# Expert weights split pair by pair, the stage's order lists rewritten, and an attention stage with its norm inside, its causal mask on TensorE and its work spread over the slots

## The chip, the cores and the metric

One core of a Trainium2 chip runs the whole program. The metric is the time of one execution on the device, in microseconds (us). Engines by their short names: PE is TensorE (PEld its weight loads), DVE is VectorE, ACT is ScalarE, POOL is GpSimd, SP is SyncE, which here only issues DMAs.

## The reference, cut to what matters

Input: 2048 tokens (batch 4, sequence 512) of width 256, and four residual steps, each on a layer norm of x:

```python
x = x + attn_a(layernorm(x))     # gated delta rule, 32 value heads; not touched by the change
x = x + ffn(layernorm(x))        # experts
x = x + attn_b(layernorm(x))     # causal attention, 16 heads of 16
x = x + ffn(layernorm(x))        # the same experts again

def ffn(x):                      # E = 64 experts of inner width 64, 8 chosen per token
    logits = x @ gate_w.T; topv, topi = top_k(logits, 8)
    W = zeros(N, E).at[rows, topi].set(softmax(topv))
    gate, up = split(einsum('nh,eih->nei', x, gu_w))
    out = einsum('nei,ehi->nh', silu(gate) * up * W[:, :, None], dp_w)
    return out + sigmoid(x @ sh_gate1_w.T) * shared_expert(x)

def attn_b(x):
    q, k, v = heads(x @ wq.T + bq), heads(x @ wk.T + bk), heads(x @ wv.T + bv)
    s = where(causal, q @ k.T / 4, -inf)
    return merge(softmax(s) @ v) @ wo.T + bo
```

## The kernel before, in words

The stages run one after another, with a barrier between them: `attn_a`, `ffn` (tag f0), `attn_b`, `ffn` (tag f1), `store`. x stays in SBUF as 16 tiles of 128 tokens. Products that need full precision are done in three passes (`three_pass`, L228): each operand is held as a high part of type fp32r and a low part, the rest; high times high, high times low and low times high are summed.

**The expert stage (`ffn`, L1194).** Work is a list of 132 units (`unit_stream`). A unit is one pair of experts (or the shared expert, group -1) on one block of 512 tokens. The 32 pairs are in 8 groups of 4; after a mixed start (units 0 to 19, group 0 and the four shared units, as the four blocks become ready) each group runs over its four blocks, 16 units. For a unit PE does `up` (12 matmuls of 512 columns into two banks), ACT a tanh (L1481), DVE three products a1, a2, a3 (L1564, L1569, L1577; the third multiplies by routing weights that DMAs bring from `held`), ACT the high part `ih` (L1442), POOL the low part `il` (L1522), and PE, two units later (LAG = 2), `down` (12 matmuls of 256 columns, L1403). The weights of a group come by two DMAs to `gur` and `dpr` (one copy of each); `split_group` then makes the high parts on ACT (L1436, 2048 elements a partition; L1437, 1024) and the low parts on POOL (L1491), once a group, three units into the group before it (for group 1: at unit 12). `guh`, `gul`, `dph`, `dpl` have two copies.

At the start of the stage each engine follows a list written out by hand (`PE_ORDER`, `VECTOR_ORDER`, `SCALAR_ORDER`, `POOL_ORDER`, `SYNC_ORDER`): T is the turn of a pair of normalized tiles by PE, h and l its high and low parts, s/r/x statistics, rstd and normalization of a block, L the router's logits, t their copy to SBUF with the shared gate, B their turn back, c and d the two halves of the routing on DVE with the exponentials e on ACT between, W and w the turn of the weights and their copy, and U0, U1, ... the units. L, B, W and T4 to T7 all use one PSUM bank, `spare`, in the order of the list (`spare_free`). Each engine runs its list in order and waits where an input is missing.

**The attention stage (`attn_b`, L1621).** First `norm_transpose` normalizes and turns all 16 tiles, in a block of its own; beside it SP loads the weights, then ACT (behind the turned tiles) makes their high parts and POOL the low parts. A second block runs 16 units (4 batches x 4 groups of 4 heads) over 21 slots. In slot s PE projects q and k of unit s, makes the scores of unit s-1 and the turned scores of unit s-2, and values, row sums and outputs of units s-2 and s-3. Each slot has 8 iterations i, one for each query or key tile and pair of heads; scores and turned scores of 512, 512, 384, 384, 256, 256, 128, 128 columns, four matmuls in the four row groups of the array (32 rows each) per iteration:

```python
own = sbank[:, :, t * P:(t + 1) * P]                                   # L1919, DVE: the diagonal block
nc.vector.tensor_tensor(own, own, causal..., ALU.add)                  # L1921
nc.vector.tensor_reduce(nm[...], sbank[:, :, 0:span_of(i)], op=max)    # L1926
```

`sbank` (two PSUM banks) is single: the scores of iteration i+1 wait for the maxima `mx` of iteration i. `tbank` is single too: turned scores of i+1 wait for the exponentials of i (ACT, L1858). `project_q`, `maxima` and `values(.., 2)` stand between iteration 7 and iteration 0 of the next slot, and DVE's `qm` (L1914) too, for which the turned scores of iteration 0 wait. POOL clears the masked half of the diagonal blocks of `pt` (L1895). Each fourth slot also holds `project_v` (two halves), each fourth `project` (the output product, two halves, L1798).

## Time and profile before

| what | us |
|---|---|
| three runs, median (lowest, highest) | 4491.38 (4481.29, 4501.97) |
| profiled execution | 4482.72 |
| its span, first to last instruction | 4481.0 |
| attention a and loading | to 2713.5 |
| experts, first time | 2713.5 to 3366 |
| attention b | 3366 to 3821 |
| experts, second time | 3821 to 4473 |

The page's engine rows read: PE 3915.5 us busy (87% of the span), DVE 3110.9 (69%), POOL 2209.0 (49%), ACT 1897.1 (42%). PE is the busiest, but a busy PE here includes matmuls that wait in the array, so what bounds a stage is read from who waits for whom in it. The row PEclk of the page, in tenths of full speed over 40 slices, is 9 or 8 nearly everywhere and 7 around the change from attention b to the second expert stage.

### The profile page before, as it was taken

Reading aid. Unit: us, or ns where it says so; the run is one execution under the profiler, and the core shown is the slowest. Engines: PE = TensorE matmul, PEld = TensorE weight load, DVE = VectorE, ACT = ScalarE, POOL = GpSimd, SP = SyncE. Lnnn points to the kernel's source line nnn. Section 1 sums busy time; section 2 is a strip of 40 time slices with the busy share of each in tenths; the row PEclk is TensorE's granted clock in tenths of the full one; section 3 lists DMA queues with packets and bytes.
Section 4 is the critical chain, followed back from the end, with each engine's and each line's share of the span. In section 5 each row is a group of like instructions: output and inputs, shape, how many; then the busy total and the mean of one; then the engine's idle time right before and its main releaser. Section 6 shows DMA issues by size and latency. Waiting matters only on the chain. (4 is left out here: it accounts for less than half of the span.)

```text
span 4481.0 us, 113320 instructions
## 1 busy us (share of the span) xinstructions
PE 3915.5 (87%) x44278; PEld 3150.5 (70%) x44278; DVE 3110.9 (69%) x5419; ACT 1897.1 (42%) x4462; POOL 2209.0 (49%) x2483
## 2 busy tenths in 40 slices
PE   4889889889888988998988986999995888699999
PEld 3677777777777777777777764788883444588887
DVE  3778888878878888778877775655554553556565
ACT  2555555555555555555555542232221332222232
POOL 0566666666666666666666662434432111244342
PEclk8899999999999999999999998999996997799999
DMA  1000000000000000000000002222210000222321
GB/s 44 2 11 12 2 12 11 2 12 12 7 7 11 12 2 12 11 2 12 12 2 11 2 2 63 86 76 88 73 50 20 1 1 1 69 86 74 89 74 62
DMA packets 61293, 127.53 MB, mean 28 GB/s; under 512 B 12376, under 2 KB 17368, under 8 KB 58592
## 3 DMA queue, kind: packets, MB, share of 16 engines
q1 hardware_dynamic: 60768, 120.29, 8.8%
q8 instruction: 359, 5.88, 0.6%
q14 instruction: 166, 1.36, 0.1%
HBM read 117.09 MB, written 3.16 MB: 27 GB/s over the span
## 5 line engine op out<-in xcount | busy, mean ns | idle before, releaser
L1522 POOL TENSOR_TENSOR f_il<-f_a,f_ih 128x512 fp32r<-128x512 f32 x264 | 342.0, 1297 | 787.4 <-ACT f_ih L1442 787.4
L835 DVE SCALAR_TENSOR_TENSOR a_bank<-d_raw,d_tabk,a_bank 128x512 f32<-128x512 f32 x768 | 567.8, 746 | 36.8 <-ACT a_bank L738 18.6
L1481 ACT ACTIVATE f_th<-f_bank 128x512 f32<-128x512 f32 x264 | 157.8, 598 | 804.3 <-PE f_bank L228 804.3
L1564 DVE SCALAR_TENSOR_TENSOR f_a<-f_th,f_bank 128x512 f32<-128x512 f32 x264 | 181.3, 687 | 402.7 <-ACT f_th L1481 402.7
L228 PE MATMUL f_bank<-f_xh,f_guh 128*128 128x512 f32 x1024 | 415.9, 406 | 0.0
L228 PE MATMUL f_bank<-f_xl,f_guh 128*128 128x512 f32 x1024 | 412.2, 403 | 0.0
L228 PE MATMUL f_bank<-f_xh,f_gul 128*128 128x512 f32 x1024 | 409.8, 400 | 0.0
L730 ACT ACTIVATE d_raw<-a_bank 128x512 f32<-128x512 f32 x256 | 153.2, 598 | 475.5 <-PE a_bank L228 470.9
L1403 PE MATMUL f_bank<-f_dph,f_ih 128*128 128x256 f32 x1024 | 292.1, 285 | 29.6 <-POOL f_il L1522 29.6
L1403 PE MATMUL f_bank<-f_dph,f_il 128*128 128x256 f32 x1024 | 292.7, 286 | 0.0
L1403 PE MATMUL f_bank<-f_dpl,f_ih 128*128 128x256 f32 x1024 | 292.4, 286 | 0.0
L228 PE MATMUL a_bank<-a_xh,a_wh 128*128 128x512 f32 x512 | 250.1, 489 | 29.0 <-DVE d_kq L850 17.7
L1010 POOL TENSOR_TENSOR d_gd<-cf,d_tabk 128x512 fp32r<-128x512 f32 x256 | 275.1, 1095 | 0.0
L1577 DVE TENSOR_TENSOR f_a<-f_a,f_wb 128x512 f32<-128x512 f32 x256 | 243.2, 950 | 40.4 <-POOL f_il L1522 15.2
L720 PE MATMUL a_bank<-a_wo,d_rn 128*128 128x256 f32 x1024 | 248.8, 386 | 1.9 <-ACT d_rn L819 1.7
L746 ACT ACTIVATE d_th<-a_bank 128x512 f32<-128x512 f32 x256 | 152.9, 597 | 229.6 <-DVE a_bank L835 225.3
L228 PEld LDWEIGHTS f_bank<-f_xh,f_gul 128*128 128x128 f32 x1024 | 197.0, 192 | 49.8
L1403 PEld LDWEIGHTS f_bank<-f_dph,f_ih 128*128 128x128 f32 x1024 | 196.8, 192 | 47.2 <-POOL f_il L1522 36.1
L228 PEld LDWEIGHTS f_bank<-f_xh,f_guh 128*128 128x128 f32 x1024 | 199.2, 195 | 37.6 <-issue 0.4
L228 PEld LDWEIGHTS f_bank<-f_xl,f_guh 128*128 128x128 f32 x1024 | 198.7, 194 | 36.9
L1017 POOL TENSOR_TENSOR d_gm<-d_et,d_tabk 128x512 f32<-128x512 f32 x128 | 134.1, 1048 | 173.6 <-ACT d_et L779 172.4
L1046 POOL TENSOR_TENSOR d_d<-d_d,d_tabk 128x512 f32<-128x512 f32 x128 | 133.1, 1040 | 162.4 <-DVE d_d L949 162.4
(304 smaller groups left out, 11632.4 us busy)
## 6 DMA issues: line engine op xcount, KB each, us to landing
f_wb<-f_held SPq DMA_DIRECT2D x512, 128.0 KB, 3.0
f_gur<-in_gu SPq DMA_DIRECT2D x16, 1024.0 KB, 6.2
a_wr<-in_w SPq DMA_DIRECT2D x16, 768.0 KB, 4.4
f_dpr<-in_dp SPq DMA_DIRECT2D x16, 512.0 KB, 7.8
a_wor<-in_wout SPq DMA_DIRECT2D x16, 256.0 KB, 4.6
x<-in_x SPq DMA_DIRECT2D x1, 2048.0 KB, 8.3
f_wb<-f_held SPq DMA_DIRECT2D x8, 256.0 KB, 4.2
out_x<-x SPq DMA_DIRECT2D x1, 2048.0 KB, 7.5
```

The lines of the kernel that those rows point to most:

```text
L228: m = nc.tensor.matmul(out, a, b, start=first and n == 0, stop=last and n == 3 * len(parts) - 1)
L720: m = nc.tensor.matmul(cbank[h][:, j * HID:(j + 1) * HID], gt[:, 2 * (HB * h + j) + v, :], wo[:, s.par, v, :], start=v == 0, stop=v == RAT ...
L730: nc.scalar.activation(raw[:, blk, :, TAPS - 1:], b3(pb(name)), ACT.Copy).then_inc(M["raw_ready"].handle, 1)
L746: nc.scalar.activation(th[:, blk % 2, :, :], b3(pb(list(USE)[blk])), ACT.Tanh, scale=0.5).then_inc(M["tanh_ready"].handle, 1)
L835: m = nc.vector.scalar_tensor_tensor(y, raw[:, blk, :, j - 1:j - 1 + P], tap(s.par, blk, j - 1), y, ALU.mult, ALU.add)
L1010: m = nc.gpsimd.tensor_tensor(gd[:, j, :, :], tile_of(core.incl, HU), wide(fact(s.par, s.c, which, HU * h, HU * h + HU), HU), ALU.mult)
L1017: nc.gpsimd.tensor_tensor(gm[:, hs(h), :], et[:, hs(h), :], wide(fact(s.par, s.c, NBETA, HU * h, HU * h + HU), HU), ALU.mult).then_inc(M[" ...
L1403: m = nc.tensor.matmul(bank[6 + j // 2][:, j % 2 * HID:(j % 2 + 1) * HID], a[:, g, cols], b, start=u.first and j % 2 == 0 and n == 0, stop ...
L1481: nc.scalar.activation(th[:, u.n % 2, :], bank[u.n % 2][:, :], ACT.Tanh, scale=0.5).then_inc(M["th"].handle, 1)
L1522: nc.gpsimd.tensor_tensor(il[:, u.n % 3, :], a3[:, u.n % 2, :], ih[:, u.n % 3, :].bitcast(F32), ALU.subtract).then_inc(M["il"].handle, 1)
L1564: nc.vector.scalar_tensor_tensor(a1[:, two, :], th[:, two, :], 1.0, bank[two][:, :], ALU.add, ALU.mult).then_inc(M["a1"].handle, 1)
L1577: m = nc.vector.tensor_tensor(a3[:, two, :], a2[:, two, :], wb[:, n % RINGW, :], ALU.mult)
```

## The change

It touches `ffn` and `attn_b` and nothing in attention a.

**Expert stage.** `split_group` becomes `split_pair`: the same work in four pieces (512 and 256 elements a partition) for the four pairs of a group, one piece at each of four following units; waits and marks go by pairs. A second bank, `turnb`, takes W and T4 to T7; `spare` keeps L and B. All five order lists are new. The three-deep ring of `ih`/`il` keeps its depth.

```diff
-        spare = bank[4]
+        spare, turnb = bank[4], bank[5]
+        split_at = {first_of[g - 1] + (9 if g == 1 else LAG + 1) + p: (g, p) for g in range(1, GROUPS) for p in range(GPAIRS)}
-        PE_ORDER = """T0 T1 L0 T2 T3 B0 U0 L1 B1 U1 W0 U2 T4 T5 L2 U3 B2 W1 U4 U5 T6 T7 L3 B3 U6 U7 W2 U8 U9 U10 U11 W3"""
-        VECTOR_ORDER = """s0 s1 x0 l0 l1 x1 c0 l2 l3 s2 d0 U0 x2 c1 U1 d1 U2 l4 l5 U3 s3 c2 U4 x3 d2 U5 l6 l7 U6 c3 U7 d3"""
-        SCALAR_ORDER = """hs h0 h1 t0 h2 h3 hg e0 t1 U0 U1 w0 e1 U2 h4 h5 t2 U3 w1 U4 e2 U5 h6 h7 t3 U6 U7 w2 e3 U8 U9 U10 U11 w3"""
-        POOL_ORDER = """r0 ls r1 lg r2 U0 U1 U2 r3"""
+        PE_ORDER = """T0 T1 T2 L0 B0 T3 U0 L1 W0 B1 U1 T4 T5 U2 W1 L2 U3 T6 U4 T7 U5 B2 L3 U6 B3 W2 U7 U8 U9 W3"""
+        VECTOR_ORDER = """s0 x0 s1 l0 x1 l1 s2 c0 l2 l3 U0 d0 s3 c1 x2 l4 U1 l5 d1 U2 x3 U3 l6 U4 U5 l7 c2 d2 U6 c3 U7 d3"""
+        SCALAR_ORDER = """h0 h1 g0 hs g1 t0 e0 h2 h3 U0 t1 g2 w0 g3 h4 U1 e1 h5 U2 U3 w1 h6 t2 U4 h7 U5 e2 t3 U6 e3 U7 U8 U9
+            w2 U10 w3"""
+        POOL_ORDER = """r0 r1 ls g0 r2 r3 U0 g1 g2 U1 U2 g3"""
-        SYNC_ORDER = """t0 g1 t1 U0 U1 w0 U2 t2 U3 U4 U5 w1 t3 U6 U7 U8 U9 U10 U11 w2 U12 U13 U14 U15 w3"""
+        SYNC_ORDER = """t0 U0 t1 U1 w0 U2 U3 U4 t2 U5 U6 g1 w1 U7 U8 U9 w2 U10 t3 U11 w3"""
-                def split_group(g):
+                def split_pair(g, p):
                     act.wait_ge(ld_group, 32 * (g + 1))
                     if g >= 2:
-                        M["dn"].wait(act, last_of[g - 2])
-                    nc.scalar.activation(guh[:, g % 2], gur[:, :, :, :], ACT.Copy).then_inc(M["g_hi"].handle, 1)
-                    nc.scalar.activation(dph[:, g % 2], dpr[:, :, :], ACT.Copy).then_inc(M["g_hi"].handle, 1)
+                        M["dn"].wait(act, last_of[g - 2] - (GPAIRS - 1 - p))
+                    nc.scalar.activation(guh[:, g % 2, :, :, cols_of(p)], gur[:, :, :, cols_of(p)], ACT.Copy
+                                         ).then_inc(M["g_hi"].handle, 1)
+                    nc.scalar.activation(dph[:, g % 2, p, :], dpr[:, p, :], ACT.Copy).then_inc(M["g_hi"].handle, 1)
...
                         u = units[int(k)]
-                        for g in range(1, GROUPS):
-                            if u.n == first_of[g - 1] + (10 if g == 1 else LAG + 1):
-                                split_group(g)
+                        if u.n in split_at:
+                            split_pair(*split_at[u.n])
```

On POOL a piece stands directly ahead of the unit's own `il`, as the whole did. In the new lists g0 to g3 are the pieces of group 0; the item `ls` is POOL's low parts of the small weights, `hs` ACT's high parts.

**Attention stage.** `norm_transpose` is no longer called. The loads and the split of the weights stand at the head of the one block; only two pairs of tiles (batch 0) are normalized and turned ahead of slot 0, and each of the other six pairs is measured (i = 1), normalized (i = 4), turned (i = 5, PE) and split (i = 5 ACT, i = 6 DVE) in slots 1, 2, 5, 6, 9 and 10. The bias of the output is added to x one batch at a time. The mask:

```diff
+                def mask(n, i):
+                    t = CHUNKS - 1 - i // 2
+                    for j in range(PAIR):
+                        m = nc.tensor.matmul(sbank[:, j, t * P:(t + 1) * P], core.ident_b, causal_b[:, :], start=False, stop=True)
+                    m.then_inc(S["s_mm"], 1)
...
                         for j in range(PAIR):
                             if a:
-                                m = nc.tensor.matmul(*a[j], start=True, stop=True)
-                                if j == PAIR - 1:
-                                    m.then_inc(S["s_mm"], 1)
+                                nc.tensor.matmul(*a[j], start=True, stop=False)
...
+                        if a:
+                            mask(s - 1, i)
...
-                            own = sbank[:, :, t * P:(t + 1) * P]
-                            nc.vector.tensor_tensor(own, own, causal[:, :].unsqueeze(1).broadcast_to([P, PAIR, P]), ALU.add
-                                                    ).then_inc(S["masked"], 1)
-                            dve.wait_ge(S["masked"], ITER * n + i + 1)
```

The turned scores of a unit run two iterations later (`LATE = 2`: iterations 2 to 7 of slot s+2 and 0, 1 of slot s+3), on PE and on ACT, so that scores of 384 columns share an iteration with turned scores of 512, and so on. PE's other work of a slot is placed so, with i the iteration behind whose mask it stands:

| i | before | after |
|---|---|---|
| ahead of 0 | q, maxima, values 2 | nothing |
| 0 | k | maxima, values 2 |
| 1 | values 3 | q |
| 2 | v half 0 or output half 0 | values 3, output half 0 |
| 3 | sums, v half 1 | k |
| 4 | values 0 | sums |
| 5 | spread, output half 1 | values 0, v half 0, turn of a pair, output half 1 |
| 6 | values 1 | spread |
| 7 | nothing | values 1, v half 1 |

ACT's and DVE's counterparts move with them; `qm` on DVE stands behind the maxima of iteration 0.

## Rows read from the trace of the kernel before

**Rows 1.** Stretch, length, busy us (instructions) PE, PEld, DVE, ACT, POOL; granted clock; DMA share, GB/s.
```profile
2713.50:2850.00 136.50, 97.23 (x452) 77.83 (x453) 80.90 (x192) 40.36 (x66) 41.80 (x30) 0.82 0.25 71
2850.00:3366.00 516.00, 502.79 (x2805) 434.43 (x2804) 304.69 (x408) 146.80 (x245) 198.06 (x129) 0.98 0.24 76
3418.00:3776.00 358.00, 287.69 (x2083) 156.14 (x2082) 189.99 (x316) 111.64 (x164) 56.74 (x133) 0.88 0.00 1
3776.00:3821.00 45.00, 36.87 (x148) 21.07 (x148) 4.68 (x9) 6.99 (x11) 4.87 (x11) 0.58 0.00 1
```

**Rows 2.** ACT in order of time, first expert stage: the tanh of units 16, 25, 26, 131.
```profile
2850.73 0.60 ACT L1481 ACTIVATE f_th<-f_bank 128x512 f32<-128x512 f32 x1 [3.12 <-PE f_bank L228]
...
2888.83 0.60 ACT L1481 ACTIVATE f_th<-f_bank 128x512 f32<-128x512 f32 x1 [3.12 <-PE f_bank L228]
...
2896.65 0.60 ACT L1481 ACTIVATE f_th<-f_bank 128x512 f32<-128x512 f32 x1 [6.70 <-PE f_bank L228]
...
3357.47 0.60 ACT L1481 ACTIVATE f_th<-f_bank 128x512 f32<-128x512 f32 x1 [3.12 <-PE f_bank L228]
```

**Rows 3.** Waits from 2850 to 3366 (us in total, times, longest).
```profile
PEld f_bank L1403 <- POOL f_il L1522: 14.3, 7, 2.2
```

**Rows 4.** POOL's groups by form, both expert stages.
```profile
L1522 POOL TENSOR_TENSOR f_il<-f_a,f_ih 128x512 fp32r<-128x512 f32 x264 | 342.0, 1297 | 787.4 <-ACT f_ih L1442 787.4
L1491 POOL TENSOR_TENSOR f_gul<-f_gur,f_guh 128x2048 fp32r<-128x2048 f32 x16 | 79.7, 4981 | 15.9 <-ACT f_guh L1436 15.9
...
L1491 POOL TENSOR_TENSOR f_swl<-f_sw,f_swh 128x512 fp32r<-128x512 f32 x2 | 2.5, 1268 | 0.1
...
L1491 POOL TENSOR_TENSOR f_dwl<-f_dw,f_dwh 128x256 fp32r<-128x256 f32 x2 | 1.5, 759 | 0.0
```

**Rows 5.** DVE at the group boundary, in order of time.
```profile
2892.03 1.67 DVE L1577 TENSOR_TENSOR f_a<-f_a,f_wb 128x512 f32<-128x512 f32 x1 [1.10 <-POOL f_il L1522]
```

**Rows 6.** PE at the start of the first expert stage: the turn W0.
```profile
2747.02 1.03 PE L1367 MATMUL f_bank<-cf,f_ex 128*64 128x128 f32 x4 [9.67 <-DVE f_lg L1531]
```

**Rows 7.** ACT there: the tanh of unit 10.
```profile
2819.79 0.60 ACT L1481 ACTIVATE f_th<-f_bank 128x512 f32<-128x512 f32 x1 [3.12 <-PE f_bank L228]
```

**Rows 8.** POOL at the head of attention b, in order of time.
```profile
3393.88 4.50 POOL L1680 TENSOR_TENSOR b_wql<-b_wr,b_wqh 128x2048 fp32r<-128x2048 f32 x1 [14.59 <-ACT b_wqh L1669]
```

**Rows 9.** PE there: the first projection of q.
```profile
3400.10 0.76 PE L228 MATMUL b_pbank<-b_xh,b_wqh 128*128 128x512 f32 x1 [8.73 <-PEq L159]
```

**Rows 10.** DVE in one slot: iterations 0, 1, 7 and the next 0.
```profile
3576.36 0.43 DVE L1921 TENSOR_TENSOR b_sbank<-b_sbank,b_causal 128x256 f32<-128x256 f32 x1 [1.44 <-PE b_sbank L1814]
3576.82 1.23 DVE L1926 TENSOR_REDUCE b_nm<-b_sbank 128x2 f32<-128x1024 f32 x1
3579.30 0.43 DVE L1921 TENSOR_TENSOR b_sbank<-b_sbank,b_causal 128x256 f32<-128x256 f32 x1 [1.25 <-PE b_sbank L1814]
...
3593.06 0.43 DVE L1921 TENSOR_TENSOR b_sbank<-b_sbank,b_causal 128x256 f32<-128x256 f32 x1 [0.61 <-PE b_sbank L1814]
...
3597.20 0.43 DVE L1921 TENSOR_TENSOR b_sbank<-b_sbank,b_causal 128x256 f32<-128x256 f32 x1 [1.44 <-PE b_sbank L1814]
```

**Rows 11.** PE around the same slot's head: projection, maxima, scores, next projection.
```profile
3572.09 0.50 PE L228 MATMUL b_pbank<-b_xh,b_wqh 128*128 128x512 f32 x1
...
3573.59 0.60 PE L1753 MATMUL b_mbank<-cf,b_nm 128*128 128x128 f32 x4
...
3575.18 0.66 PE L1814 MATMUL b_sbank<-b_k,b_q 32*128 32x512 f32 x1 [0.42 <-DVE b_qm L1914]
...
3576.24 0.50 PE L228 MATMUL b_pbank<-b_xh,b_wqh 128*128 128x512 f32 x1
```

**Rows 12.** PE's output product, grouped by form.
```profile
L1798 PE MATMUL b_ybank<-b_wo,b_ot 128*128 128x256 f32 x128 | 32.4, 411 | 1.7 <-DVE x L1905 0.9 <-DVE b_ot L1954 0.8
```

**Rows 13.** PE in attention a: 16-bit matmuls of 128 columns in a row.
```profile
156.09 0.22 PE L652 MATMUL a_bank<-d_tt,d_bh 128*128 128x128 f16 x1
156.15 0.22 PE L654 MATMUL a_bank<-d_tt,d_bl 128*128 128x128 f16 x1
```

More of the change, by code:

```diff
@@ L1207, in ffn @@
         LAG = 2
+        IRING = LAG + 1
         units = unit_stream()
@@ L1376, in up @@
                     else:
-                        M["g_lo"].wait(pe, u.group, 1)
+                        M["g_lo"].wait(pe, u.group, 2 * u.pair + 1)
                     w = slice(u.pair * P, (u.pair + 1) * P)
@@ L1392, in down @@
                     else:
-                        M["g_lo"].wait(pe, u.group, 2)
+                        M["g_lo"].wait(pe, u.group, 2 * u.pair + 2)
                     if u.n == 0:
@@ L1691, in attn_b, with _, turn @@
         span_of = lambda i: SPAN[i // 2]
-        SLOTS = UNITS_B + 5
+        SLOTS, LATE = UNITS_B + 5, 2
         LAST_V = lambda b: 2 * (b + 1)
+        pair_at = {NGRP * (g // 2 - 1) + 1 + g % 2: g for g in range(2, TILES // 2)}
+        turn_bank = lambda g: mbank if g == 1 else pbank
+        pair_cols = lambda a, g: a[:, :, g * 2 * P:(g + 1) * 2 * P].rearrange("p k (t n) -> p t k n", t=2)
+        turned4 = lambda b_: b_[:, :].rearrange("p (t k n) -> p t k n", t=2, k=KT)
         with nc.Block() as block:
+            @block.sync
+            def _(sp):
+                loads(sp)
             @block.tensor
             def _(pe):
+                def turn(g):
+                    pe.wait_ge(S["norm"], 2 * (g + 1))
+                    if g >= 2:
+                        pe.wait_ge(S["k_ev"], NGRP * (g // 2 - 1) + 1 + g % 2 + 1)
+                    for j in range(2):
+                        for kk in range(KT):
+                            m = nc.tensor.transpose(turn_bank(g)[:, (j * KT + kk) * P:(j * KT + kk + 1) * P],
+                                                    xn[:, g % 2, j, kk * P:(kk + 1) * P], core.ident)
+                    m.then_inc(S["turn"], 1)
                 def project_q(n):
@@ L1699, in project_q @@
                     tok = slice(b * SEQ, (b + 1) * SEQ)
+                    pe.wait_ge(s_lo, 6)
+                    pe.wait_ge(S["x_lo"], 2 + sum(at < n for at in pair_at))
                     if n:
@@ L1871, in _, with power, bias @@
                             nc.scalar.activation(raw[:, n % 2, :], obank[:, :], ACT.Copy).then_inc(S["o_ev"], 1)
+                        if i == 3 and s < UNITS_B:
+                            act.wait_ge(S["k_mm"], s + 1)
+                            if s >= R3:
+                                act.wait_ge(S["t_mm"], ITER * (s - R3 + 1))
+                            nc.scalar.activation(k[:, s % R3, :], pbank[:, :], ACT.Identity,
+                                                 bias=bqk[:, NGRP + s % NGRP:NGRP + s % NGRP + 1]).then_inc(S["k_ev"], 1)
+                        if i == 5 and s in pair_at:
+                            high(pair_at[s])
             @block.gpsimd
             def _(pool):
-                for b in range(BATCH):
+                def power(g):
+                    t = slice(2 * g, 2 * g + 2)
+                    pool.wait_ge(S["mean"], 2 * g + 2)
+                    nc.gpsimd.tensor_scalar(rstd[:, t], mv[:, t, 1], LN_EPS, None, ALU.add).then_inc(S["eps"], 1)
+                    pool.wait_ge(S["eps"], g + 1)
+                    nc.gpsimd.tensor_tensor(rstd[:, t], rstd[:, t], core.consts[:, 0:2], ALU.pow).then_inc(S["rstd"], 1)
+                def bias(b):
+                    pool.wait_ge(S["norm"], CHUNKS * (b + 1))
                     nc.gpsimd.tensor_tensor(core.x[:, CHUNKS * b:CHUNKS * (b + 1), :], core.x[:, CHUNKS * b:CHUNKS * (b + 1), :],
@@ L1890, in _ @@
                         c, p = i // 2, 1 - i % 2
-                        if n and i == 4:
+                        if i == 1 and n + 2 in pair_at:
+                            power(pair_at[n + 2])
+                        if i == 0 and n % NGRP == 2 and n // NGRP + 1 < BATCH:
+                            bias(n // NGRP + 1)
+                        if n and i == 3:
                             widen(n - 1)
@@ L1927, in _ @@
                                                     axis=AX.X, op=ALU.max, negate=True).then_inc(S["mx"], 1)
-                        if i in (2, 3) and s % NGRP == 0 and s < UNITS_B:
-                            b, half = s // NGRP, i - 2
+                        if i == 0 and 2 <= s < UNITS_B + 2:
+                            n = s - 2
+                            dve.wait_ge(S["n_mm"], n + 1)
+                            if n >= 2:
+                                dve.wait_ge(S["t_mm"], ITER * (n - 1))
+                            nc.vector.tensor_tensor(qm[:, n % 2, :], mbank[:, :], q[:, n % R3, :], ALU.add
+                                                    ).then_inc(S["shifted"], 1)
+                        if i == 1 and s in pair_at:
+                            measure(pair_at[s])
+                        if i == 4 and s in pair_at:
+                            normalize(pair_at[s])
+                        if i == 6 and s in pair_at:
+                            low(pair_at[s])
+                        if i in (5, 7) and s % NGRP == 0 and s < UNITS_B:
+                            b, half = s // NGRP, (i - 5) // 2
                             dve.wait_ge(S["v_mm"], 2 * b + half + 1)
```

177 lines of the change are left out of this document (103 added, 74 removed).

## The prediction

> **What bounds the kernel now.** I read the stages first: busy time and clock by stretch, then who waits for whom in each, then the instructions in order of time around the waits.
>
> Expert stage, steady part: PE is busy for 502.8 of 516.0 us [rows 1], so it is the bound. The tanh of units 16 and 25 start 38.10 us apart, 4.233 us a unit, and nothing but PE ends ACT's waits. At a change of group the pace breaks: unit 26 comes 7.82 us after unit 25 [rows 2]. PE then waits for POOL's low part `il`, 14.3 us in 7 places [rows 3], because POOL works on the whole of the next group's low parts (4.98 us, and half as much again for the down weights) ahead of `il` [rows 4]. Over the 115 intervals to unit 131 the stage takes 506.7 us where 115 x 4.233 = 486.8 would do: 20 us over six changes of group, 3.3 each. Some 2 of the 3.3 are the wait, the rest a drop of the granted clock to half behind it (mean 0.98 in the stretch).
>
> Expert stage, start: PE works 97.2 of 136.5 us, at a mean clock of 0.82 [rows 1]. It is latency of the routing chain: the turn W0 comes only 33.5 us into the stage [rows 6], and unit 10's tanh at 106.3 [rows 7]. From there to unit 16 it takes 30.9 us for six units, 5.5 more than the pace, mostly the first split of a group.
>
> Attention b: to the first q projection 34.1 us pass [rows 9]. POOL's low parts wait 14.6 us for ACT, which does the high parts of the weights behind all turned tiles [rows 8]. In the loop, 358 us for 16 slots, PE is busy 288 at a clock of 0.88 and DVE 190 [rows 1]: neither is full, they hand one buffer to and fro. One turn of the wheel at 512 columns is 2.94 us: mask 0.43 and its gap 0.03, maxima 1.23, then 1.25 until the next scores are there [rows 10]. Between iterations 7 and 0 stand 4.14 us, as q, maxima, a values product and `qm` all come ahead of the scores.
>
> **The change part by part.** Sums are against the profiled execution, 4482.7 us; the median of the runs is 8.7 above it, and I add that at the end.
>
> *1. Groups split by pairs.* A piece costs POOL 1.27 + 0.76 = 2.03 us (same shapes, [rows 4]), and stands between two `il` of 1.30. POOL's unit becomes 3.3 of 4.23 us, so it fits; PE's wait goes, and with it the clock drop behind it. On ACT a piece is a quarter of each copy, well within its idle 3.1 us a unit [rows 2]. The DMA of the next group still starts after the last piece, some six units before SP asks for it. Removed: 20 us at six changes, twice, as the second stage is as long as the first: -39. For the first change of group (units 10 to 16) 5 of the 5.5 us: -10 in both. If the cover fails, a piece delays `il` by up to 2.0 us, but `down` uses it about 3 us later, so little reaches PE.
>
> What speaks against it: DVE's product with the routing weights, L1577, takes 1.67 us and waits 1.10 more beside POOL's long work [rows 5]: two inputs in SBUF, and POOL reading SBUF too. 28 pieces a stage instead of 7 wholes are 28 chances of being held up. I take it as hidden, since the product is next needed behind a tanh one unit later.
> The Trainium skill (SBUF — State Buffer, section "SBUF: two separate sides") has this as a rule: such a VectorE instruction and a GpSimd one exclude each other for a whole instruction, whoever starts first. The trace agrees with its 1.67 us. By the rule a shorter piece holds DVE for 1.3 us at most instead of 5.
>
> *2. Start of the expert stage.* Taken away: W0 need not wait for B1 and the second half of block 1's logits, as W has its own bank, and the turned tiles 4 to 7 no longer stand behind B. Added: the logits L0 now wait for the small weights' parts, which ACT makes behind g0, and g0 needs the group's DMA: L0 and B0 come some 4 us later (estimate, from the DMA's landing about 10 us into the stage and 1 us for the piece). T2 moves ahead of L0, T3 behind B0. Walking the lists by hand, with the spacing of a 512-column matmul (1.50 / 6 = 0.25 us, [rows 11]) for logits and `up`, W0 comes at 27 instead of 33.5. Behind it PE has work queued: unit 1's `up` 3, units 2 to 9 8 x 4.23 = 34, four turns, two logits and the small turns 8, 45 in all to unit 10; 1.6 to its first half; and some 6 of waits (T5 for its bank, DVE's routing): 27 + 45 + 1.6 + 6 = 80. The clock will not be full all the time; I add 5. Unit 10's tanh at 85 instead of 106: -21, rounded to -20 a stage, -40. Ends: PE was idle for 39 us, so at most -32 a stage (some idle at the very head stays); at worst +5, if L0's 4 us are passed on and nothing is gained.
>
> *3. Head of attention b.* Loads land some 9 us in (estimate from the last issue and an observed landing of 5 to 6); ACT then splits 1.9 + 0.6 at once, POOL 4.5 + 1.3 [rows 8, 4]. q starts at about 15.5 us instead of 34.1: -18.5. Slot 0 keeps q, k and both halves of v, but the first scores no longer stand behind unit 1's q (six matmuls at half clock, 2.6): -2.5. Together -21. Normalization of the later tiles goes into DVE's gaps of 1.0 to 1.4 us an iteration [rows 10]; their turns cost PE 0.55 each, counted below.
>
> *4. Loop of attention b.* The old wheel of a slot without throttle is 16.70 (3576.36 to 3593.06, a slot with both halves of v in it) and 4.14 [rows 10]: 20.8; some 19.8 without v (estimate: a half shows with 0.5). New wheel: the mask's 0.46 goes, 8 times. Of the 4.14 the wheel itself has 0.46 + 0.43 + 1.25 = 2.14 (mask, maxima of 128 columns, scores of 512); the other 2.0, what stood ahead of iteration 0, go too. Two mask matmuls come: at the spacing of 16-bit matmuls of 128 columns, 0.056 us [rows 13], 0.11 an iteration. Because the turned scores lag by two, six of eight iterations wait for the wider of the two, 0.2 us each. Sum: 19.8 - 3.7 - 2.0 + 0.9 + 1.2 = 16.2. Now PE's side: in an iteration it is free only for the maxima plus 0.2. q and k (1.50 each [rows 11]) stand against 1.4 and 1.15, spread 1.0 against 0.6, values 1 and 0 against 0.6 and 0.9; overshoots sum to 2.0. Plain slot 18.2. An output half is 32.4 / 8 = 4.0 us busy [rows 12], 3.6 of issue: +6.5 a pair of halves, where before +5.4, because nothing hides it any more; v +3 a batch (before +1); six turns +3. 16 x 18.2 + 3 x 6.5 + 3 x 3 + 3 = 323 against 358. The 358 hold some 22 us of half clock (336 by the same sum). I leave 15 in the new loop, PE being busier but not full: 338, -20. Bounds: -35 (no half clock) and +8 (half clock over the same 86 us, in a loop that PE now bounds).
> The Trainium skill (TensorE: Matmul & The Clock Gate, section "The mechanism") says weight loads overlap running matmuls only in another row group. The mask is full-height, so by it two loads would show: about 0.1 us each (the 16-bit loads of rows 13's stretch), 16 a slot, +25 in all. In rows 13 the loads are hidden at a spacing of 0.056, so I do not take it.
>
> *5. Tail.* 45 us at a clock of 0.58 [rows 1]; the turned scores end two iterations later: +2.
>
> **Sum.** -39 - 10 - 40 - 21 - 20 + 2 = -128: 4355 for a profiled execution, 4363 for a median of runs.
>
> **Rivals.**
> a) The start lists gain nothing (part 2 at 0): L0's lateness and the tanh of unit 3 standing ahead of w1 on ACT eat what W's bank gives. For: ACT has 30 items in order and one late DMA ahead of them. 4363 + 40 = 4403.
> b) The loop of attention b gains nothing (part 4 at 0): PE is full in seven of eight iterations, each half clock costs it whole. For: overshoots in my own sum. 4383.
> c) The pieces hold DVE or POOL up and PE still waits, 1 us at each of 56 pieces: +56, less what is still gained: 4420. Against: the 3 us of slack of `down`.
> d) The mask's loads show: 4388.
> e) Slower than before: TensorE's clock stays at its lower level through attention b's loop. PE's issue there is about 19 us a slot at 2.4 GHz; at 1.2 GHz 38, and 16 slots are 610 instead of 338: 4635. It decides from 127 / 272 = 47% of the loop's extra on: the kernel is slower if about half the loop runs so. For: the head ran at 0.50 and the tail at 0.58 though PE was busy 82% there [rows 1]. Against: 0.88 in the old loop, with more gaps.
>
> **How the numbers follow.** Likeliest case 0.55; a 0.15, b 0.13, c 0.05, d 0.05, better than the bounds of the sum (both starts near -32, loop -30) 0.05, e 0.02. Range for 8 in 10: from all good, -128 - 20 - 15 = -163 (4328; I take 4325), to a and a part of b together, 4418. Measurement tells 0.5% (22 us) from no change; every case but e and a pile of a, b and c lies beyond it: faster 0.96, within 0.02, slower 0.02.
>
> **What would show it.** Unit 16 to 131 in 487 to 490 us and no wait of `down` for `il` (part 1); unit 10's tanh near 85 us into each stage (2); q at 15 to 17 us and the first scores near 31 instead of 52 (3); slots of 18 to 19 without extras, near 25 with output halves, DVE no longer the one that PE waits for in iterations 1, 3, 5, 6 (4). It is wrong if `il` still delays PE, if W0 stays near 33, or if slots stay at 20.

## The result, and the profile after

| | us |
|---|---|
| before, median of 4 (lowest, highest) | 4491.27 (4481.29, 4501.97) |
| after, median of 4 | 4329.48 (4325.88, 4332.83) |
| ratio, 95% interval | 0.9639 [0.9616, 0.9663] |
| profiled execution, before and after | 4482.72, 4328.92 |
| its span | 4481.0, 4327.0 |

The change takes 162 us off, where I forecast 128. The forecast of 4363 was 33 us too high; the range of 4325 to 4418 holds the time near its lower end.

By stages, each from its first DMA issue to that of the next. The inner borders are the starts of three tanh in the expert stages, and the first and the last maxima of the loop (DVE) in attention b:

| us | before | after | moved | forecast |
|---|---|---|---|---|
| attention a (not touched) | 2713.7 | 2720.8 | +7.1 | 0 |
| experts 1: start to unit 10 | 106.1 | 77.9 | -28.2 | -20 |
| unit 10 to 16 | 30.9 | 25.4 | -5.5 | -5 |
| unit 16 to 131 | 506.7 | 486.8 | -19.9 | -19.5 |
| end | 9.0 | 9.0 | 0 | 0 |
| attention b: head | 53.4 | 29.6 | -23.8 | -21 |
| loop | 356.5 | 327.7 | -28.8 | -20 |
| tail | 45.0 | 42.9 | -2.1 | +2 |
| experts 2 | 651.8 | 599.0 | -52.8 | -44.5 |

Attention a, with one and the same code, took between 2712 and 2732 us in the profiles of this study. So a difference of up to 20 us between two whole profiles can come from there, and I compare the stages.

Page of the kernel after, the engines' busy time and the granted clock in tenths over 40 slices: PE is busy for nearly as long as before (3915.5 us), in a shorter span.

```profile
PE 3886.8 (90%) x44534; PEld 3123.2 (72%) x44534; DVE 3025.7 (70%) x5291; ACT 1904.4 (44%) x4558; POOL 2244.8 (52%) x2594
...
PEclk9899999999999999999999999899998999799999
```

The same stretches as in [rows 1], now: start of the first expert stage to unit 16, unit 16 to the end, loop of attention b, tail.

```profile
2720.80:2824.10 103.30, 87.62 (x455) 71.72 (x456) 75.52 (x192) 40.38 (x78) 45.59 (x42) 0.88 0.32 94
2824.10:3319.90 495.80, 492.79 (x2802) 427.99 (x2801) 294.42 (x408) 150.18 (x281) 208.97 (x165) 1.00 0.24 79
3349.50:3677.20 327.70, 306.25 (x2350) 159.62 (x2354) 149.38 (x230) 114.39 (x168) 68.88 (x146) 0.95 0.00 1
3677.20:3720.10 42.90, 34.46 (x164) 20.29 (x164) 4.40 (x8) 7.92 (x13) 5.71 (x13) 0.68 0.00 0
```

The start is 33 us shorter, the steady part runs at 1.00 instead of 0.98, the loop at 0.95 instead of 0.88. ACT in the first expert stage, the tanh of units 10, 16, 25, 26 and 131, to be laid beside [rows 2, 7].

```profile
2798.73 0.60 ACT L1487 ACTIVATE f_th<-f_bank 128x512 f32<-128x512 f32 x1 [3.08 <-PE f_bank L228]
2824.12 0.60 ACT L1487 ACTIVATE f_th<-f_bank 128x512 f32<-128x512 f32 x1 [3.12 <-PE f_bank L228]
...
2862.22 0.60 ACT L1487 ACTIVATE f_th<-f_bank 128x512 f32<-128x512 f32 x1 [2.29 <-PE f_bank L228]
2866.46 0.60 ACT L1487 ACTIVATE f_th<-f_bank 128x512 f32<-128x512 f32 x1 [2.29 <-PE f_bank L228]
...
3310.96 0.60 ACT L1487 ACTIVATE f_th<-f_bank 128x512 f32<-128x512 f32 x1 [3.12 <-PE f_bank L228]
```

Unit 26 comes 4.24 us behind unit 25, not 7.82. The waits for `il` from 2824 to 3320 were 14.3 us in 7 places [rows 3]. Now one is left for PE and one for its weight loads, at the stage's last unit:

```profile
PEld f_bank L1409 <- POOL f_il L1528: 1.1, 1, 1.1
...
PE f_bank L1409 <- POOL f_il L1528: 0.9, 1, 0.9
```

POOL and DVE at the same change of group, in order of time, beside [rows 4, 5]: POOL's piece of 128x512 and its 128x256, then `il`, then the next piece; DVE's product with the routing weights.

```profile
2860.44 1.74 POOL L1497 TENSOR_TENSOR f_gul<-f_gur,f_guh 128x512 fp32r<-128x512 f32 x1
2862.14 0.73 POOL L1497 TENSOR_TENSOR f_dpl<-f_dpr,f_dph 128x256 fp32r<-128x256 f32 x1
2863.42 1.30 POOL L1528 TENSOR_TENSOR f_il<-f_a,f_ih 128x512 fp32r<-128x512 f32 x1 [0.55 <-ACT f_ih L1449]
2864.67 1.74 POOL L1497 TENSOR_TENSOR f_gul<-f_gur,f_guh 128x512 fp32r<-128x512 f32 x1
```
```profile
2864.41 0.85 DVE L1583 TENSOR_TENSOR f_a<-f_a,f_wb 128x512 f32<-128x512 f32 x1
```

A piece costs 2.5 us and not 2.03; POOL is 3.7 us busy of the unit's 4.23 and waits only 0.55. It fits with less room than I gave it. DVE's product takes 0.85 us here, where it took 1.67 at the old change of group. What stood beside that 1.67 [rows 5] was not POOL's long work, which had ended at 2890.68, but two `il` in a row:

```profile
2890.64 2.51 POOL L1522 TENSOR_TENSOR f_il<-f_a,f_ih 128x512 fp32r<-128x512 f32 x2
```

The piece of 2864.67 starts while DVE's product of 2864.41 is still running, and takes 1.74 us. Where POOL came first, it was the other way round, POOL short and DVE long:

```profile
4206.67 1.30 POOL L1497 TENSOR_TENSOR f_gul<-f_gur,f_guh 128x512 fp32r<-128x512 f32 x1
```
```profile
4206.76 1.75 DVE L1583 TENSOR_TENSOR f_a<-f_a,f_wb 128x512 f32<-128x512 f32 x1
```

Of the 64 pieces of this size, 58 took 1.72 to 1.76 us, and each of these started while a DVE instruction with two inputs in SBUF was running; the other 6 took 1.26 to 1.30 us, and none of them did.

The turn W0 and the first q projection on PE, against [rows 6, 9]: 25.5 us into the expert stage (33.3 before), 16.5 us into attention b (33.6).

```profile
2746.39 0.63 PE L1373 MATMUL f_bank<-cf,f_ex 128*64 128x128 f32 x4 [1.65 <-DVE f_ex L1563]
...
3336.41 0.79 PE L228 MATMUL b_pbank<-b_xh,b_wqh 128*128 128x512 f32 x1 [9.21 <-POOL b_wvl L1690]
```

DVE in a plain slot of attention b's loop, against [rows 10]: maxima of iterations 0 and 1, and of iteration 0 of the next slot.

```profile
3596.05 1.23 DVE L2006 TENSOR_REDUCE b_nm<-b_sbank 128x2 f32<-128x1024 f32 x1 [1.31 <-PE b_sbank L1768]
3597.19 0.68 DVE L2013 TENSOR_TENSOR b_qm<-b_mbank,b_q 128x512 f32<-128x512 f32 x1
3598.72 1.23 DVE L2006 TENSOR_REDUCE b_nm<-b_sbank 128x2 f32<-128x1024 f32 x1 [0.85 <-PE b_sbank L1768]
...
3614.03 1.23 DVE L2006 TENSOR_REDUCE b_nm<-b_sbank 128x2 f32<-128x1024 f32 x1 [1.65 <-PE b_sbank L1768]
```

A plain slot is 17.98 us. PE's waits for DVE (waited for, us in total, times, longest), first before, 3464.8 to 3757, then after, 3391.1 to 3656.5; both stretches are 13 slots:

```profile
PE b_sbank L1814 <- DVE b_nm L1926: 42.0, 64, 1.5
PE b_sbank L1814 <- DVE b_qm L1914: 5.4, 13, 0.4
```
```profile
PE b_sbank L1844 <- DVE b_nm L2006: 10.9, 23, 0.7
```

PE's wait for the maxima falls from 42.0 to 10.9 us, and that for `qm` is gone. The loop is not PE's alone for that: e5 below shows that DVE's part still counts in most iterations.

### The profile page after: what moved, and what is told of

It is laid out like the page before. It is cut to its first block and busy times, and to the rows that moved or that the text cites. A ratio compares the mean times of both kernels' runs of the same rounds, so it can differ in the third digit from the quotient of the medians.

```text
span 4327.0 us, 113953 instructions
## 1 busy us (share of the span) xinstructions
PE 3886.8 (90%) x44534; PEld 3123.2 (72%) x44534; DVE 3025.7 (70%) x5291; ACT 1904.4 (44%) x4558; POOL 2244.8 (52%) x2594
## 5 line engine op out<-in xcount | busy, mean ns | idle before, releaser
L228 PE MATMUL f_bank<-f_xh,f_guh 128*128 128x512 f32 x1024 | 406.9, 397 | 0.0
L1583 DVE TENSOR_TENSOR f_a<-f_a,f_wb 128x512 f32<-128x512 f32 x256 | 219.0, 855 | 23.8 <-POOL f_il L1528 0.9
L228 PE MATMUL a_bank<-a_xh,a_wl 128*128 128x512 f32 x512 | 210.1, 410 | 0.0
```

Source lines behind the costliest of these rows:

```text
L228: m = nc.tensor.matmul(out, a, b, start=first and n == 0, stop=last and n == 3 * len(parts) - 1)
L1583: m = nc.vector.tensor_tensor(a3[:, two, :], a2[:, two, :], wb[:, n % RINGW, :], ALU.mult)
```

## The experiments

The theory that the runs were to test: the two stages' parts of the change add up; in the expert stages the pieces give the 25 us behind unit 10 and the lists the 28 ahead of it; in attention b mask and placement each give a part of the loop; and what I mis-sized is time at the lower clock. e1 to e6 test the parts, e7 to e12 one place each. The granted clock has two levels in the records, 1.2 and 2.4 GHz (0.5 and 1.0); "half clock" below is the time at 0.5.

### The two stages apart

**e1** has the new `ffn` and the old `attn_b`, **e2** the old `ffn` and the new `attn_b`.

> The kernel before with the new expert stage alone; attention b as before. Theory (the gains of the stages add up, each is made inside its own stage): each expert stage 599 us instead of 652, attention b still 455, in all 106 us less than before, near 4385. Rival (the stages share the gain: attention b starts at another clock behind a denser expert stage, or the new order only pays beside the new attention): attention b moves by over 5 us, or the sum of this run's gain and that of the attention alone misses 162 by over 15 us.

> The kernel before with the new attention b alone; expert stages as before. Theory: attention b 400 us instead of 455, expert stages 652, in all 55 us less, near 4436. Rival (it was the denser expert stage ahead that kept the clock up in the new attention): attention b stays above 410.

Measured: e1 4383.36 us, ratio 0.9766 [0.9750, 0.9782]; its expert stages 599.3 and 598.2 us, its attention b 453.9. e2 4435.82 us, 0.9881 [0.9866, 0.9896]; attention b 404.3 us, expert stages 649.4 and 653.4. The product of the ratios is 0.9650, inside the interval of both together. e1's attention b is 0.9 us from that of before, e2's 4.1 us from that of after. The stages don't lean on each other.

### Pieces without lists, lists without pieces

**e3**: the old lists and one bank, each `hg`/`lg` now four pieces. **e4**: the new kernel with all four pieces of a later group at one unit:

```diff
-        split_at = {first_of[g - 1] + (9 if g == 1 else LAG + 1) + p: (g, p) ...}
+        split_at = {first_of[g - 1] + (10 if g == 1 else LAG + 1): g ...}       # e4
...
+                            for p in range(GPAIRS):
+                                split_pair(split_at[u.n], p)
```

> The kernel before with the weights of a group split in four pieces at four units, and nothing else: old order lists, one bank for turns, logits and weights, group 0 split in four pieces in a row where it was split whole, old attention b. Theory (part 1 of the prediction is worth 20 us over six changes of group and 5 at the first): units 16 to 131 in 487 us instead of 507, the first change 5 less, in all 50 us less than before, near 4441. Rival (the new lists are needed, since the pieces at units 11 to 14 fall into the start with POOL and DVE full): no wait at the six later changes, but nothing gained or something lost before unit 16: 40 us or less.

> The kernel after, but from group 1 on all four pieces are made at one unit (12 for group 1, three units into the group for the others), so POOL has 8 us of work ahead of that unit's low part again. Everything else as after. Theory (the gain of the split is its spreading over four units, not the new lists): each of the 14 changes of group costs 2 to 3.6 us again, expert stages 599 + 23 = 622 us, 40 to 50 us more than after, near 4375. Rival (with the new lists PE has enough queued to ride over POOL's 8 us): less than 15 us more than after.

Measured (first expert stage; attention b is the old one in e3, the new one in e4):

| us | unit 10 at | 10 to 16 | 16 to 131 | stage | ratio |
|---|---|---|---|---|---|
| before | 106.1 | 30.9 | 506.7 | 652.8 | |
| e3, pieces | 107.4 | 25.8 | 486.8 | 629.1 | 0.9896 [0.9878, 0.9915] |
| e4, lists | 78.1 | 29.9 | 513.0 | 629.9 | 0.9776 [0.9761, 0.9791] |
| after, both | 77.9 | 25.4 | 486.8 | 599.1 | 0.9639 [0.9616, 0.9663] |

Each half gives its own part and nothing of the other's. e3, tanh of units 25 and 26, then e4's:

```profile
2897.81 0.60 ACT L1487 ACTIVATE f_th<-f_bank 128x512 f32<-128x512 f32 x1 [2.29 <-PE f_bank L228]
...
2902.05 0.60 ACT L1487 ACTIVATE f_th<-f_bank 128x512 f32<-128x512 f32 x1 [2.29 <-PE f_bank L228]
```
```profile
2865.47 0.60 ACT L1488 ACTIVATE f_th<-f_bank 128x512 f32<-128x512 f32 x1 [3.11 <-PE f_bank L228]
...
2872.63 0.60 ACT L1488 ACTIVATE f_th<-f_bank 128x512 f32<-128x512 f32 x1 [6.04 <-PE f_bank L228]
```

and e4's waits from 2827 to 3349:

```profile
PEld f_bank L1409 <- POOL f_il L1530: 19.6, 7, 3.1
PE f_bank L1409 <- POOL f_il L1530: 16.8, 7, 2.7
DVE f_a L1585 <- POOL f_il L1530: 12.0, 6, 2.0
```

Four pieces in a row hold `il` up more than the one whole did (19.6 against 14.3 us), and the steady part is 6 us longer than before (513.0 against 506.7; 512.9 against 505.2 in the second stage). e4 lost more than I expected of it, 58 us of the median and not 40 to 50.

### Mask and placement in attention b's loop

**e5** is the new kernel with the mask back on DVE (L1919 to L1921 of before put back, scores with `stop=True`, no `mask(...)`). **e6** is the old kernel with only the mask on TensorE (both lines of the diff that make it, `project_q` and the rest where they were).

> The kernel after with the mask back on DVE (an addition of 256 elements a partition ahead of the maxima, 0.43 us) and no mask matmuls; placement, lateness and norm as after. Theory (the wheel of scores and maxima bounds the iterations, and PE, denser, keeps its clock): each iteration that the wheel bounds gets 0.46 - 0.11 = 0.35 longer, those that PE bounds nothing: 1.5 to 2.5 us a slot, attention b 24 to 40 us above the 400 of the kernel after, if the clock falls again more. Rival (PE bounds the new loop, DVE has room): under 10 us more than after, since 0.11 of matmuls leaves PE in each iteration.

> The kernel before with the mask on TensorE in attention b alone: old placement, turned scores in the same iteration as their scores' slot, norm in its own block, old expert stages. Theory (the mask is worth 0.35 us in each of eight iterations that the wheel bounds, 128 in all, and the falls of the clock come from PE's pauses in the old placement, so they stay): 2.8 us a slot, loop 358 - 45 = 313 if the clock stays where it was, with at least half of the 86 us at half clock left. Rival (the clock falls because PE waits for DVE's mask at each turn): nearly no half clock left in the loop, 65 us less or more.

Loop, us (half clock in it), all profiles of each kind:

| | mask on DVE | mask on PE |
|---|---|---|
| old placement | 356.5 (82) before, 363.7 (106) e1, 363.5 (105) e3 | 341.4 (75) e6 |
| new placement | 344.0 (41) e5 | 327.7 (34) after; six other profiles of the same loop 323.9 to 329.3 (24 to 38) |

e5 is 4344.08 us, 0.9685 [0.9659, 0.9712]; e6 4458.31, 0.9937 [0.9915, 0.9958]. The old loop varies by 7 us with its half clock. By the profiles of before and after the mask gives 15 to 16 us in either placement, and the placement 12.5 to 14 with either mask. Where the old loop with the mask on DVE is taken at 363, as in e1 and e3, the mask in the old placement and the placement under the old mask are 7 more. It is the placement that keeps the clock up: the mask alone leaves 75 us at half clock. Placement here is the order of PE's work, the lateness of the turned scores and the norm inside the loop; of these only the lateness has runs of its own, e7 and e9. Both runs moved attention b the way I expected, and both by less: e5's is 17 us above that of after, not 24 to 40, and e6's loop is 341 us, not 313. The loops of e5 and of e6, columns as in [rows 1]:

```profile
3348.05:3692.05 344.00, 295.11 (x2100) 149.85 (x2100) 200.92 (x358) 114.66 (x168) 68.59 (x146) 0.94 0.00 1
```
```profile
3420.98:3762.40 341.42, 299.94 (x2332) 164.98 (x2331) 136.09 (x189) 111.15 (x163) 56.74 (x133) 0.89 0.00 1
```

In a plain slot of e5 the eight intervals between maxima are 2.94, 2.93, 2.66, 2.45, 2.18, 1.97, 1.73 and 2.32 us, 19.18 in all; after, with the mask on PE, they are 2.67, 2.72, 2.41, 2.50, 1.94, 1.86, 1.81 and 2.07, 17.98 in all. When DVE gets the mask and PE loses it, five of the eight get 0.21 to 0.27 longer, near the 0.25 that a turn through DVE loses by it (0.46 there less 0.21 on PE, below). So these five are still set by that turn. One gets 0.11 longer, and two get shorter: those PE sets alone.

Two maxima in a row in e6, then PE's first scores between them:

```profile
3529.62 1.23 DVE L1930 TENSOR_REDUCE b_nm<-b_sbank 128x2 f32<-128x1024 f32 x1 [1.65 <-PE b_sbank L1743]
3532.36 1.23 DVE L1930 TENSOR_REDUCE b_nm<-b_sbank 128x2 f32<-128x1024 f32 x1 [1.51 <-PE b_sbank L1743]
```
```profile
3530.97 0.69 PE L1822 MATMUL b_sbank<-b_k,b_q 32*128 32x512 f32 x1
```

and the same scores before, between the maxima of 3576.82 and the mask of 3579.30 [rows 10]:

```profile
3578.11 0.69 PE L1814 MATMUL b_sbank<-b_k,b_q 32*128 32x512 f32 x1 [0.19 <-DVE b_nm L1926]
```

One turn is 2.74 us where it was 2.94, and DVE's gap 1.51 where it was 1.25. Of these 0.26 us, 0.20 are the mask: from the first scores to DVE's first instruction pass 1.39 us, where it was 1.19. The other 0.06 lie ahead of the scores, which here start 0.12 us behind the end of the maxima and not 0.06. PE has no idle time ahead of them; it comes from the k projection. The same stretch, first scores to DVE, by iteration (us, the least at the full clock, so without other work of DVE in between):

| iteration | 0 | 2, 3 | 4, 5 | 6, 7 |
|---|---|---|---|---|
| before | 1.18 | 0.98 | 0.76 | 0.55 |
| e6, mask on PE | 1.40 | 1.18 | 0.97 | 0.76 |
| e5, new placement, mask on DVE | 1.17 | 1.18 | 0.97 | 0.75 |
| after, new placement, mask on PE | 1.39 | 1.40 | 1.18 | 0.97 |

So the mask costs PE 0.21 us at every width and saves DVE 0.46. I had taken 0.11. By the rule of the Trainium skill that I set aside (TensorE: Matmul & The Clock Gate, "The mechanism") it would be the 0.11 and two loads of 0.1, 0.31. The runs lie half way between that and the hidden loads of [rows 13]; what the other 0.1 us is, no run separates.

### Turned scores one iteration later instead of two

I had costed 0.2 us in six iterations for scores that share an iteration with wider turned scores. The table above bears it out: 0.20 to 0.22 in each of iterations 2 to 7, e5 against before and after against e6. **e7** sets `LATE = 1`, where only three differ.

> The kernel after with the turned scores one iteration late instead of two. Theory (an iteration takes as long as the wider of its two products, so lateness two costs 0.2 us in six iterations): only three iterations hold unequal widths, 0.6 us a slot gained, 10 us in all, given back in part where the turned scores of iteration 0 now wait for qm, which DVE makes behind the maxima of iteration 0 (up to 1 us a slot). Attention b between 392 and 402. Rival (the second iteration of lateness is what keeps PE from waiting for qm): 0.5 to 1.5 us a slot lost, attention b above 408.

Measured: 4457.23 us, 0.9932 [0.9907, 0.9956]. The loop took 450.5 us instead of 327.7, 190 of it at half clock. Neither the theory nor the rival had that. PE and DVE of e7, one iteration:

```profile
3572.56 1.13 PE L1844 MATMUL b_sbank<-b_k,b_q 32*128 32x512 f32 x4 [0.95 <-DVE b_nm L2006]
3573.49 1.06 PE L1846 MATMUL b_tbank<-b_qm,b_k 32*128 32x512 f32 x4
3574.49 0.28 PE L1768 MATMUL b_sbank<-b_causal_b,ident_b 128*128 128x128 bf16 x2
...
3574.81 1.23 DVE L2006 TENSOR_REDUCE b_nm<-b_sbank 128x2 f32<-128x1024 f32 x1 [2.35 <-PE b_sbank L1768]
```
```profile
3351.60:3802.10 450.50, 422.16 (x2354) 237.59 (x2358) 148.58 (x230) 115.14 (x169) 68.39 (x147) 0.79 0.00 1
```

Four scores start together and four turned scores only behind them, 0.93 us later. The code says why: scores of iteration i use the row groups of `i % 2`, turned scores those of `1 - it % 2`, and with an odd lateness both stand in the same row groups. **e9** turns the parity round:

```diff
-        c, p = it // 2, 1 - it % 2
+        c, p = it // 2, it % 2          # and the same on the turned side, with LATE = 1
```

> The kernel after with the turned scores one iteration late, as in the run that lost 128 us, but with the two pairs of heads of the turned scores in the other order, so that in each iteration scores and turned scores stand in different row groups of the array again. Theory (that run lost because both products of an iteration stood in the same row groups and ran one behind the other, 1.06 and 1.06 us instead of beside each other): the loss goes, attention b within 12 us of the kernel after, better by up to 10 where only three iterations are of unequal width, worse by up to 1 us a slot where turned scores wait for qm. Rival (it lost because turned scores of iteration 0 wait for qm with one iteration of lateness): attention b stays above 450 us, iteration 0 at 4.2 us.

Measured: 4321.82 us, 0.9623 [0.9596, 0.9649]; loop 326.1 us, 30 of it at half clock. That was the whole cause of e7. The plain slot is 18.03 us. Scores and turned scores are now equally wide in iterations 3, 5 and 7, and the intervals that end there are 0.21 us shorter each (2.20, 1.73, 1.60 against 2.41, 1.94, 1.81). The one behind iteration 0 is 0.65 longer (3.32 against 2.67), as the turned scores of iteration 1 now wait for `qm`. Iterations 2, 4 and 6 stay unequal and keep their 0.21. So one iteration of lateness more costs 0.6 us in widths and gives 0.65: a draw.

### The start of the expert stage

**e8** puts `hs` first on ACT (`hs h0 h1 g0 g1`), so that the router's small weights come early. **e10** does that and puts L0 ahead of T2 on PE, and l1 ahead of x1 on DVE. **e11** is the new kernel with W and T4 to T7 in `spare` again (`spare = turnb = bank[4]`, and on ACT `w1 t2` ahead of U3).

> The kernel after with the high parts of the small weights (hs) first in ACT's list of the expert stage, as before the change, instead of behind the first piece of group 0; nothing else. Theory (the router's logits L0 wait for them, 11 us into the stage where 7 would do, and the routing chain is the path to the steady part): L0, B0 and W0 come 2 to 4 us earlier, unit 16's tanh too, 4 to 8 us less over both stages. Rival (something else of the chain, the half clock or the gate and weights' way through DRAM, comes last): unit 16 moves by under 1 us.

> The kernel after with, at the start of the expert stage, hs first on ACT, L0 ahead of T2 on PE and the low parts l0 and l1 ahead of x1 on DVE. With hs first alone L0 still began 11.2 us into the stage, behind T2, which waits for x1. Theory (the routing chain of block 0 is the path; L0 was held by its place in the lists): L0 at 7 to 8 us, B0 and W0 3 us earlier, units 10 and 16 2 to 3 us earlier in each stage. Rival (from unit 2 on PE has all it can do and the chain of block 1, T2 and T3, now later, comes last): W0 earlier but unit 16 within 1 us of the kernel after, or later.

> The kernel after with one bank for logits, turns back, turned weights and the tiles 4 to 7, as before the change; ACT's w1 and t2 come one item earlier, as one bank needs it; all other lists as after. Theory (part 2 of the prediction: W's own bank is what brings W0 forward): unit 10's tanh 5 to 15 us later than the 78 of the kernel after. Rival (the order of the lists does it, with W0 ahead of B1; the bank is hardly ever waited for): under 3 us.

| us | L0 at | W0 at | unit 10 at, 1st and 2nd stage | half clock in the stages | time, ratio |
|---|---|---|---|---|---|
| before | 7.5 | 33.3 | 106.1, 106.4 | 65, 65 | |
| after | 11.1 | 25.5 | 77.9, 77.7 | 24, 21 | 4329.48, 0.9639 [0.9616, 0.9663] |
| e8 | 11.2 | 25.5 | 77.8, 77.6 | 24, 21 | 4325.04, 0.9635 [0.9612, 0.9658] |
| e10 | 8.1 | 22.4 | 74.2, 74.4 | 14, 17 | 4322.25, 0.9625 [0.9599, 0.9651] |
| e11 | 11.2 | 25.1 | 81.0, 82.3 | 21, 24 | 4338.81, 0.9663 [0.9632, 0.9693] |

e8 gains nothing, as L0 still stands behind T2. e10 gains 3.5 us a stage in the traces, which the ratio can't tell from none. e11 loses 3.1 and 4.6 us in the traces, between its theory (5 to 15) and its rival (under 3): of the 28 us the second bank gives about 4, the lists the rest. And its W0 comes as early as with two banks; what the one bank delays is W1 (39.2 instead of 38.5) and W2 (65.2 instead of 61.5). Which of the moves in the lists gives how much of the other 24, no run takes apart.

### Filling the waits

**e12** is e10 with matmuls of unused result where PE waits (3 ahead of T0, 1 each ahead of L0, T2 and B0; 6 at the head of attention b).

> The kernel is e10_logits_first plus filler matmuls on TensorE where it waits (fp32, 128 rows x 512 columns, results never read, 0.85 us each at full clock): in each expert stage 3 ahead of the first T section, 1 ahead of each of L0, T2 and B0, and 6 at the head of attention b behind the first turn, in the 9 us in which PE waits for POOL's low parts of the queries' weights. Theory: the size that I got wrong is the half clock, and the clock falls because PE idles before; filled waits then keep 2.4 GHz. The half-clock time of the expert stages goes down from 13.8 and 17.1 us, that of attention b's loop from about 35 us toward nothing, each stage is 1 to 3 us shorter, attention b about 3 to 5 us, and the time is 7 to 10 us under e10's: about 4314 us, unit 10's tanh at 72 to 73 us of a stage instead of 74.2. Rival: the waits were for the data, not the clock; the fillers stand ahead of real work (6 x 0.85 = 5.1 us a stage, up to 10 us at half clock), and the clock falls anyway: no gain, 4322 to 4335 us, with unit 10's tanh at 75 to 79 us and half-clock time as in e10.

Measured: 4321.53 us, 0.9625 [0.9612, 0.9638]; unit 10 at 74.4 us; half clock in the stages 7 and 7 us. Start of the stage to unit 16, head and loop of attention b, first in e10, then in e12:

```profile
2722.40:2822.00 99.60, 84.86 (x455) 69.55 (x456) 77.61 (x192) 40.39 (x79) 45.61 (x42) 0.93 0.31 98
3317.80:3347.40 29.60, 12.70 (x50) 8.46 (x50) 8.25 (x18) 4.87 (x7) 13.33 (x11) 0.60 0.21 74
3347.40:3675.00 327.60, 306.25 (x2350) 159.69 (x2354) 149.33 (x231) 114.49 (x168) 68.71 (x146) 0.95 0.00 1
```
```profile
2723.60:2823.40 99.80, 89.51 (x468) 70.73 (x469) 76.94 (x192) 40.34 (x79) 45.69 (x42) 0.97 0.31 98
3319.20:3347.60 28.40, 17.83 (x62) 10.43 (x62) 8.28 (x19) 4.87 (x7) 13.32 (x11) 0.82 0.22 77
3347.60:3676.20 328.60, 306.91 (x2350) 160.06 (x2354) 149.32 (x231) 114.38 (x168) 68.58 (x146) 0.95 0.00 1
```

The clock followed the theory in the start and in the head (0.93 to 0.97, 0.60 to 0.82), the time followed the rival. Attention b's head is 1.2 us shorter, which says nothing: with one and the same code it took 28.4 us in e8 and 33.1 in e9. The loop keeps its half clock (34 us in both). Either the lower clock in the new start stood beside waits for data and cost nothing, or the fillers took what it gave; a run with the fillers in front of nothing but waits was not made, so which of the two stays open.

## Why the prediction was right, and where its sizes were off

Four of the five parts went the way that was forecast, the small one of the tail the other way, and the stages that the change touches lost 161 us against 128. Nearly the whole miss is in three sizes: the start lists (17 us), the loop (9) and the tail (4). The result lies 4.5 us above the lower end of the range, and so close to the case of "both starts near -32, loop -30", which I had given 0.05.

**Part 1** (pieces, -49 forecast): -25.4 in the first stage, -24.2 in the second. Right to 1 us a stage, and e3 shows that it is the pieces. The cover was thinner than I wrote: 2.5 us a piece and not 2.03, so 3.7 of 4.23 us on POOL. My worry, DVE's product beside POOL, went the other way: its mean fell from 0.95 to 0.86 us. I had misread the row, too: its 1.67 us stood beside a short `il` and not beside the long work. As the rule of the Trainium skill has it (SBUF — State Buffer, "SBUF: two separate sides") whichever of the two starts first holds the other until it is done. The traces agree from both sides. Before, the longest product took 5.07 us and had started 0.09 us behind one of POOL's whole low parts (4274.72 and 4274.63, 4.61 us long); and POOL's 1.74 us for a piece whose shape takes 1.27 [rows 4] stand only where DVE's product had started first. That is the 0.5 us that my price for a piece lacked.

**Part 2** (start lists, -40 forecast, -57 measured) is the term most off: 17 of the 33 us. The mechanism was right, W0 at 25.5 (forecast 27) although L0 is 3.6 us later (forecast 4). From W0 to unit 10 I had 45 of work, 1.6 to the first half, 6 of waits and 5 for the clock, 58; it took 52.3. PE's waits there add up to 3.8 us, and the stretch has a mean clock of 0.97: 3 us at half clock, which cost it 1.6 at most. The work of 45 holds. So waits 2 and clock 3.4 too many, W0 1.5: 7 us a stage, and 1 more for having rounded 21 down to 20. My reason for the earlier W0, that W has its own bank, fell with e11: the bank is 4 of the 28 us, and W0 owes it nothing. What the lists do is to put W0 ahead of B1 and of unit 1.

**Part 3** (head, -21): -23.8. q 16.5 us into the stage (forecast 15.5), the first scores at 28.2 (forecast 31, before 51.6). This is read from the traces; no run takes the head apart from the loop.

**Part 4** (loop, -20): -28.8. The sum for a plain slot, 18.2, met 17.98, but by errors that cancel. Eight masks are 1.7 us and not 0.9, the six widths 1.3 (1.2 costed), and that leaves 0.9 for overshoots where I had 2.0. The terms that I named for these don't reach 2.0 either: 0.1, 0.35 and 0.4 for q, k and spread, and at most 0.25 and 0.2 for values 1 and 0, whose matmuls last 0.85 and 1.07 us before. I had also called the loop PE's; e5 shows five of eight intervals still set by the turn through DVE. Slots with output halves 24.55 (forecast 24.7), with v 21.1 (21.2), with a turn 18.57 (18.75). What was mis-sized most is the lower clock, 15 us in the sum: it stays at 1.0 from 3377.7 to 3661.0, and its 34 us of half clock lie in the first two and the last of the 16 stretches. These take 62.3 us, where two slots with a turn and seven intervals of a plain slot would take 53.0 (an estimate, 2 x 18.57 + 15.9): 9 us for the clock and for filling and emptying the loop together. I took over the falls of the old loop, which e5 and e6 show to belong to its placement: 75 to 106 us of half clock in the old one, 24 to 41 in the new, whichever engine has the mask. In the old kernel's 13 slots PE waits 42 us for the maxima, in the new one's 11.

**Part 5** (tail, +2): -2. The mean clock there is 0.68 instead of 0.58, which could make up for the late turned scores; no run tests it.

**The rivals.** a, b and c did not come: e3 and e4 against c and a, e5 and e6 against b. d came half true (0.21 instead of 0.11 an iteration, some 13 us of its 25 over 16 slots), and was hidden in the sum by overshoots costed too high. e did not come in this kernel, but e7 is its kin: a loop with 190 us of half clock is 123 us longer, still 0.7% faster than before. The addition of 8.7 us for the median was no good guess: the profile after lies at its median (4328.9 and 4329.5).

## What to carry to other kernels

A long job on a helper engine that stands ahead of a short one on the path is worth cutting in pieces only if the pieces are spread; in a row they cost more than the whole did (e4). A helper's piece is to be priced beside what the other engine does at that moment, not by its shape alone: here 1.74 us instead of 1.27. Price the work between two hand-overs at full clock, and take the time at the lower clock from the waits that remain, not from the old kernel's share. When interleaved matmuls use row groups by parity, a shift of one side by an odd number of steps needs the parity turned too.

## What the runs showed of the hardware

Two products with 32 rows and 512 columns run side by side when they take different row groups (in e6 both start at 3530.97 and both are done 1.14 us later) and one after the other when they take the same (0.93 us between the starts, 1.99 in all, in e7): 123 us over this loop, in which 156 us more at half clock are contained. Two full-height 16-bit matmuls of 128 columns behind them cost 0.21 us at every width, though such matmuls in a row are 0.056 apart. A POOL and a DVE instruction with two inputs in SBUF each held each other up: a piece took 1.74 us in the 58 cases in which it started during such a DVE instruction, and 1.26 to 1.30 in the 6 others. And a mean clock raised from 0.60 to 0.82 in a head that waits for another engine gave neither it nor the loop behind it a time outside what the same code shows anyway (e12).
